# The patch embedding of a vision transformer block: two tiles on uncentred input weights, with the mean taken off behind the product

## The chip, the cores and the metric

The kernel runs on one core of a Trainium2 chip. The metric is the device time of one execution in microseconds (us); the time before is the median of 3 runs. Five engines matter: PE (matmul), DVE and ACT (elementwise work), POOL (small elementwise work) and SP, which here only issues DMAs. Each engine runs its own list of instructions in order and waits on semaphores. DMAs are also issued from ACT's list.

## The reference, cut to what matters

64 images of 96x96x3 become 36 patches each of 768 numbers, are normalised, multiplied by a 768x256 matrix, normalised again, and get a class token and positions (37 tokens per image). An attention block with 16 heads and a feed-forward block with product-key experts follow. The change touches the first lines, the patch embedding, and the preparation of constants.

```python
def _layernorm(x, w, b):
    mu  = mean(x);  var = mean((x - mu)**2)
    return (x - mu) * rsqrt(var + EPS) * w + b
y = _layernorm(patches, ln1_w, ln1_b)             # rows of 768
y = einsum('bnp,pd->bnd', y, lin_w) + lin_b       # 768 -> 256
y = _layernorm(y, ln2_w, ln2_b)
h = concat([cls_token, y]) + pos_embedding        # 37 tokens
h = h + attention(norm(h));  h = h + ffn(norm(h))
sim = einsum('btphn,hkpn->pbthk', (h @ Wq), keys) # inside ffn
```

Per row, the first normalisation and the product are `rstd * (x @ W - mu * colsum(W)) + ln1_b @ lin_w + lin_b`, with `W = ln1_w * lin_w` by rows and `colsum` the sum of W over its 768 rows. If the column means are first taken off W, giving Wc, this is `rstd * (x @ Wc) + ...`, and mu is not needed.

## The kernel before, in words

There are two blocks, one after the other. The first (to about 300 us) does the embedding and the attention in 22 tiles of 3 images (112 rows: 111 tokens and one spare). The second does the feed-forward part in 19 tiles of 128 tokens. Intermediate tokens go through DRAM. The change lies in the first block only.

The tiles are software-pipelined. `steps` (L57) calls each engine's `body` once per step; `has(k)` says whether tile t+k exists, and `body` handles several tiles at once, in a written order: tile t+3's input is split and its statistics taken, tile t+2 goes through `linear` and `embed`, tile t+1 gets its k, q, v, tile t its scores, tile t-1 its output. So in the first steps (t = -3, -2, -1) only the early parts run. Each engine keeps that order strictly: an instruction that waits holds up all that follows on its engine.

Matmuls of the embedding are done in a split form: x and W are each rounded to a high part (`xT_hi`, `lin_hi`, by ACT) and a remainder (`xT_lo`, `lin_lo`, by DVE), and three products per chunk of 128 are added (L1041 to L1043): 6 chunks, 18 matmuls, into `ps_l`. A product of two unrounded f32 operands shows as two instructions.

Setup before tile 0's product:

- SP issues, in this order: `xT` of tile 0, `lin_w`, `x` of tile 0, `xT` and `x` of tile 1, `wqf` and `keys`, the attention weights (`loads_a2`), four mask pieces, twelve loads of rows (`loads_rows`, pieces of 36, 1 and 37 rows), then tile 2's inputs (L516 to L532). ACT issues `ident`, `ln1_w`, `ln1_b` (`loads_lin`), the bias and `parity`. `w_a` counts all of `loads_a`, `loads_a2` and the mask; `w_lin` counts `lin_w` and `loads_lin`; `w_b` the rows.
- DVE multiplies `lin_w` by `ln1_w` (`fold_gain`, L642) when `w_lin` is complete.
- PE, at its first step, runs `prepare`: `column_means` (L939: a 128x128 matrix of 1/768 times `lin_f`, which leaves the column mean in every partition of `ps_m`), `bias_product` (L929: `ln1_b`, repeated to 112 columns by ACT, L918, times `lin_w`) and `fold_similarities` (L1027: 16 small products of `wqf` and `keys` with a contraction of 64, for the feed-forward block).
- DVE's `centre` takes the mean off (L650), ACT rounds (`round_weights`, L841), DVE forms the remainder (L655). Then DVE's `embed` of tile 0 runs `fold_bias`, which begins with `bf16_masks` (L660, L663; it waits for all of `w_a`), and only then y (L722).
- PE's `linear` of tile 0 waits for `lin_lo`.

After y of a tile, DVE takes its statistics, weighs it (`weigh`; for tile 0 after `positions`, L673, which waits for `w_b`), makes the tokens h (L751) and their statistics; POOL turns these into `rstd` and `shift` (L585 to L590); ACT writes the normalised tokens `hn` (L829); PE transposes them (L987), ACT copies the transposes to `hnT` (L856), and PE projects v, k, q.

SP, after tile 2's inputs, waits for `mask_ready` (L533), writes the mask into `diag` and `sum_lhs` with five DMAs, and then issues tile 3's inputs and 4 MB of weights for the second block (`loads_b`).

Of the kernel before, what the change touches and what calls it, by code (L numbers as in the profile page):

```python
# [47 lines left out]
EPS = 1e-5  # L48
BIG = 65536.0
# [30 lines left out]
def vit_tower(nc, I, out, h1_dram):  # L80
    with ExitStack() as ctx:
# [9 lines left out]
        ln1_w = sb("ln1_w", [128, KP])  # L91
        ln1_b = sb("ln1_b", [128, KP])
# [25 lines left out]
        rep_ready = sem("rep_ready")  # L118
# [3 lines left out]
        share_ready = sem("share_ready")  # L122
        col_mean_ps = sem("col_mean_ps")
        centred = sem("centred")
        lin_hi_ready = sem("lin_hi_ready")
        lin_lo_ready = sem("lin_lo_ready")
        simw_hi_ready = sem("simw_hi_ready")
        bias_ps = sem("bias_ps")
        pos_ready = sem("pos_ready")
        pos_zero = sem("pos_zero")  # L130
# [27 lines left out]
        with ExitStack() as cp:  # L158
            def sp_(name, shape, dt=F32):
                return cp.enter_context(nc.sbuf_tensor(name, shape, dt))  # L160

            lin_w = sp_("lin_w", [128, KP, D])
            lin_f = sp_("lin_f", [128, KP, D])
            lin_c = sp_("lin_c", [128, KP, D])
            mask_f = sp_("mask_f", [128, 2 * C + 2 * HB * C])
            wqf = sp_("wqf", [RET, 2 * PH, D])
            keys = sp_("keys", [RET, 2 * PH, NK])
            ln1_b_rep = sp_("ln1_b_rep", [128, KP, C])
            share = sp_("share", [128, 128])
# [185 lines left out]
        with ExitStack() as ca:  # L355
            def sa(name, shape, dt=F32):
# [61 lines left out]
            rstd1_ready = sem("rstd1_ready")  # L418
            rstd2_ready = sem("rstd2_ready")
# [34 lines left out]
            loads_lin = [  # L454
                (ident[:, :], I["ident"]), (ln1_w[:, :], I["ln1_w"]), (ln1_b[:, :], I["ln1_b"]),
            ]
            loads_a = [(lin_bias[:, :], I["lin_b"].to_broadcast([C, D])), (parity[:, :], I["parity"])]
            loads_a2 = [
                (wv[:, :, :], I["wv"]), (wk[:, :, :], I["wk"]), (wq[:, :, :], I["wq"]),
                (bk[:, :], I["bk"]), (bq[:, :], I["bq"]), (bv[:, :], I["bv"].to_broadcast([C, D])),  # L460
# [3 lines left out]
            loads_rows = []  # L464
            for g in range(G):
                loads_rows += [
                    (ln2_w[g * S + 1:(g + 1) * S, :], I["ln2_w"].to_broadcast([NP_, D])),
                    (pos_add[g * S + 1:(g + 1) * S, :], I["ln2_b"].to_broadcast([NP_, D])),
                    (pos_add[g * S:g * S + 1, :], I["cls"]),
                    (pos[g * S:(g + 1) * S, :], I["pos"]),  # L470
                ]
# [5 lines left out]
            n_loads_lin = 16 * (len(loads_lin) + 1)  # L477
# [4 lines left out]
            def _(sp):  # L482
# [42 lines left out]
                sp.wait_ge(mask_zero, 1)  # L525
                for dst, src in loads_mask:
                    sp.dma_start(dst, src).then_inc(w_a, 16)
                sp.wait_ge(pos_zero, 3)
                for dst, src in loads_rows:
                    sp.dma_start(dst, src).then_inc(w_b, 16)  # L530
# [16 lines left out]
            def _(pool):  # L547
                pool.memset(mask_f[:, :], 0.0).then_inc(mask_zero, 1)
                pool.memset(share[:, :], 1.0 / PD).then_inc(share_ready, 1)
                pool.memset(ln2_w[:, :], 0.0).then_inc(pos_zero, 1)  # L550
                pool.memset(pos_add[:, :], 0.0).then_inc(pos_zero, 1)
                pool.memset(pos[:, :], 0.0).then_inc(pos_zero, 1)
# [14 lines left out]
                def rstd_x(t, j, u):  # L567
# [3 lines left out]
                    make_rstd(0, t, mv1[:, u, 1:2], rstd[:, 0, u:u + 1], rstd1_ready)  # L571

# [58 lines left out]
            def _(dve):  # L631
# [6 lines left out]
                def fold_gain():  # L638

                    dve.wait_ge(w_lin, n_loads_lin)  # L640
                    for k in range(0, KP, KG):
                        dve.tensor_tensor(lin_f[:, k:k + KG, :], lin_w[:, k:k + KG, :],  # L642
                                          ln1_w[:, k:k + KG].unsqueeze(2).to_broadcast([128, KG, D]),
                                          ALU.mult).then_inc(fold_ready, 1)

# [898 lines left out]
```

## Time and profile before

| | us |
|---|---|
| median of 3 runs | 661.64 (661.11 to 662.29) |
| the profiled execution | 662.02, its span 660.2 |
| PE busy in the span | 624.2 (95%) |
| DVE busy | 555.0 (84%) |
| ACT busy | 386.7 (59%) |
| POOL busy | 232.7 (35%) |

The span runs from the first to the last instruction of the one profiled execution, and all times in the rows below count from its start. The granted clock says at which share of 2.4 GHz the chip let PE run. In a timeline row the number in brackets is how long the engine had stood idle before the instruction, with what ended that. Matmuls overlap, so the distance between two starts is what one costs, not its own duration.

### The profile page before, as it was taken

To read this page: it belongs to the slowest core of one execution; us is meant where nothing else is said; L and a number is where in the kernel's file an instruction comes from. 1 tells how busy PE (TensorE), PEld (TensorE's weight loads), DVE (VectorE), ACT (ScalarE), POOL (GpSimd) and SP (SyncE) were. 2 spreads that over 40 slices of the span, in tenths; PEclk is the share of its full clock that TensorE was granted. 3 is DMA by queue.
4 is the path that set the end of the run, shared out by engine and by line. 5 is a ranking of instruction groups with operands and counts; after the bars stand their busy time and mean duration, and the time that the engine had idled before them with its cause. 6 is when DMAs were issued, how large, how long until landed. Compare 5 with 4: busy or idle time off the path is not lost.

```text
span 660.2 us, 16531 instructions
## 1 busy us (share of the span) xinstructions
PE 624.2 (95%) x6320; PEld 565.5 (86%) x6320; DVE 555.0 (84%) x1157; ACT 386.7 (59%) x697; POOL 232.7 (35%) x431
## 2 busy tenths in 40 slices
PE   4799999999999999796999999999999999999977
PEld 3678888888888887686989999999999999999975
DVE  4476878888888888754999999999999999999994
ACT  2226353536353536527877777777777777777640
POOL 1155757565656566720222112122222221101110
PEclk9779999999999999898899999999999999999989
DMA  8472222121212111003333333444444433333430
GB/s 255 111 303 76 68 61 88 52 94 51 95 49 97 49 55 40 14 10 123 65 70 76 72 69 71 86 88 89 89 88 88 89 69 64 62 64 66 81 79 13
DMA packets 25683, 53.30 MB, mean 81 GB/s; under 512 B 3782, under 2 KB 14320, under 8 KB 24928
## 3 DMA queue, kind: packets, MB, share of 16 engines
q1 hardware_dynamic: 19744, 33.56, 15.9%
q0 software_dynamic: 5184, 18.88, 15.7%
q8 instruction: 32, 0.52, 0.3%
q10 hardware_dynamic: 704, 0.19, 0.2%
q14 instruction: 19, 0.16, 0.1%
HBM read 28.87 MB, written 4.85 MB: 51 GB/s over the span
## 4 chain that ended last, share of the span: by engine, by line
PE 51%; ACT 2%; DVE 1%; issue 1%; DVEq 0%; ACTq 0%
PE ps_o L1457 10%; PE ps_s L217 5%; PE ps_s L218 5%; PE ps_s L216 5%; PE ps_s L1446 5%; PE ps_yl L216 3%; PE ps_yl L218 3%; PE ps_yl L217 3%; PE ps_o L1431 3%; PE ps_o L1433 3%; PE ps_o L1432 3%; PE ps_x L259 1%; PE ps_x L260 1%; PE ps_x L261 1%; PE ps_x L248 1%
## 5 line engine op out<-in xcount | busy, mean ns | idle before, releaser
L1188 POOL DMA_DIRECT2D coef<-pair x36 | 31.8, 882 | 254.1 <-DVE pair L1252 214.3
L604 POOL TENSOR_TENSOR diag<-nident,mx 112x448 bf16<-112x448 f32 x88 | 85.0, 988 | 32.6 <-DVE mx L698 32.6
L1388 ACT ACTIVATE epair<-pair,neg_lse 128x1024 f32<-128x1024 f32 x76 | 81.2, 1141 | 17.8 <-DVE neg_lse L1231 17.8
L1239 DVE TENSOR_TENSOR pair<-sims 128x1024 f32<-128x1024 f32 x76 | 91.3, 1224 | 0.0
L1457 PE MATMUL ps_o<-up,wT 128*128 128x256 f32 x304 | 71.5, 390 | 5.0 <-DVE wT L1283 5.0
L865 ACT ACTIVATE kT<-ps_x,bk 128x112 f32<-128x112 f32 x44 | 13.2, 350 | 102.8 <-PE ps_x L1010 102.8
L1457 PEld LDWEIGHTS ps_o<-up,wT 128*128 128x128 f32 x304 | 59.4, 196 | 14.6 <-DVE wT L1283 5.5
L1341 ACT ACTIVATE gate<-ps_s,bg 128x256 f32<-128x256 f32 (+1 forms) x80 | 30.5, 469 | 53.6 <-PE ps_s L218 53.6
L698 DVE TENSOR_REDUCE mx<-ps_s 112x4 f32<-112x448 f32 x88 | 49.9, 610 | 3.3 <-PE ps_s L963 2.6
L216 PE MATMUL ps_yl<-hfT_hi,down_lo 128*128 128x256 f32 (+1 forms) x160 | 47.1, 294 | 5.4 <-ACT silu L1352 5.4
L1252 DVE SCALAR_TENSOR_TENSOR pair<-pair,best,epair 128x1024 f32<-128x1024 f32 x38 | 48.6, 1279 | 0.0
L1252 DVE SCALAR_TENSOR_TENSOR coef<-pair,best,epair 128x1024 f32<-128x1024 f32 x38 | 48.4, 1274 | 0.0
L216 PE MATMUL ps_s<-hfT_hi,wg_lo 128*128 128x256 f32 (+1 forms) x160 | 47.1, 294 | 0.0
L216 PE MATMUL ps_s<-hfT_hi,wu_lo 128*128 128x256 f32 (+1 forms) x160 | 45.9, 287 | 0.4 <-DVE wg_lo L772 0.4
L217 PE MATMUL ps_yl<-hfT_hi,down_hi 128*128 128x256 f32 (+1 forms) x160 | 46.0, 287 | 0.0
L218 PE MATMUL ps_yl<-hfT_lo,down_hi 128*128 128x256 f32 (+1 forms) x160 | 46.0, 287 | 0.0
L1041 PE MATMUL ps_yl<-lin_lo,xT_hi 128*112 128x256 f32 x132 | 40.5, 307 | 5.0 <-DVE xT_lo L734 5.0
L217 PE MATMUL ps_s<-hfT_hi,wg_hi 128*128 128x256 f32 (+1 forms) x160 | 44.5, 278 | 0.0
L218 PE MATMUL ps_s<-hfT_lo,wg_hi 128*128 128x256 f32 (+1 forms) x160 | 44.5, 278 | 0.0
L218 PE MATMUL ps_s<-hfT_lo,wu_hi 128*128 128x256 f32 (+1 forms) x160 | 44.4, 278 | 0.0
L217 PE MATMUL ps_s<-hfT_hi,wu_hi 128*128 128x256 f32 (+1 forms) x160 | 44.4, 278 | 0.0
L1431 PE MATMUL ps_o<-wd_lo,hid_hi 128*128 128x256 f32 x152 | 42.9, 283 | 0.7 <-DVE hr L1290 0.7
(153 smaller groups left out, 1946.5 us busy)
## 6 DMA issues: line engine op xcount, KB each, us to landing
coef<-pair POOLq DMA_DIRECT2D x36, 512.0 KB, 5.0
xT<-in_xT SPq DMA_DIRECT2D x22, 336.0 KB, 4.4
xin<-in_x SPq DMA_DIRECT2D x22, 336.0 KB, 4.7
hx<-h_dram SPq DMA_DIRECT2D x19, 128.0 KB, 3.8
hr<-h_dram SPq DMA_DIRECT2D x19, 128.0 KB, 3.4
h_dram<-h SPq DMA_DIRECT2D x21, 111.0 KB
out<-hr SPq DMA_DIRECT2D x18, 128.0 KB, 1.9
down<-in_down SPq DMA_DIRECT2D x1, 1024.0 KB, 7.7
```

What stands on the lines that cost most here:

```text
L216: pe.matmul(dst, w_lo[:, k, cols], hfT_hi[:, p % 2, k, 0:w], start=k == 0, stop=False)
L217: pe.matmul(dst, w_hi[:, k, cols], hfT_hi[:, p % 2, k, 0:w], start=False, stop=False)
L218: last = pe.matmul(dst, w_hi[:, k, cols], hfT_lo[:, p % 2, k, 0:w], start=False, stop=k == KD - 1)
L604: pool.tensor_tensor(diag[0:C, heads, :], nident[:, :].unsqueeze(1).to_broadcast([C, HB, C]), mx[:, heads].unsqueeze(2).to_broadcast([C, H ...
L698: dve.tensor_reduce(mx[:, b * HB:(b + 1) * HB], ps_s[0:C, b, 0:HB * C].rearrange("p (h k) -> p h k", h=HB), AX, ALU.max).then_inc(max_read ...
L1041: pe.matmul(ps_l[0:C, 0:D], xT_hi[:, k, :], lin_lo[:, k, :], start=k == 0, stop=False)
L1239: dve.tensor_tensor(pair[:, n, :, :], sims[:, t % 2, 0, n, 0:XR].unsqueeze(2).to_broadcast([128, XR, NK]), sims[:, t % 2, 1, n, :].unsquee ...
L1252: dve.scalar_tensor_tensor(dst, pair[:, n, :, :].rearrange("p a b -> p (a b)"), best[:, n, T8 - 1:T8], epair[:, n, :, :].rearrange("p a b ...
L1388: act.activation(epair[:, n, :, :], pair[:, n, :, :], ACT.Exp, bias=neg_lse[:, n:n + 1]).then_inc(q["epair_ready"], 1)
L1431: pe.matmul(ps_out[:, 0:D], hi, wd_lo[:, m, :], start=m == 0, stop=False)
L1446: i = pe.matmul(ps_g[:, m // 4, (m % 4) * 128:(m % 4 + 1) * 128], coef[:, half, m * 128:(m + 1) * 128], ident[:, :], start=half == 0 and m ...
L1457: i = pe.matmul(ps_out[:, 0:D], wT[:, m, :], up[:, m, :], start=False, stop=m == NE // 128 - 1)
```

## The change

The first two tiles (NU = 2) use W as it is after `fold_gain`, not centred: `first_hi` and `first_lo` are its rounded part and remainder. Their mean is taken off behind the product: y = rstd * ps_l - off, with off = colsum * (mean * rstd) - lin_bias. POOL makes mean * rstd (`mr`), DVE makes `off`, one more operation for each of the two tiles.

`column_means` and `bias_product` become one product, `row_products`: a 33-column stationary operand (`ln1_wb`: `ln1_w` in column 0, `ln1_b` in column 32, zeros between) against `lin_w`, straight from the loaded weights. ACT copies the resulting rows to SBUF (`copy_rows`), and PE spreads them over all partitions with two products of contraction 1 (`spread_rows`), issued after the first third of tile 0's `linear`. `fold_similarities` moves behind tile 0's `linear`, and its operands now lie in two halves of 64 partitions that are used in turn, each with its own pair of PSUM banks.

Centring for tiles 2 and later happens in the meantime: DVE's `centre` at the end of step -2, ACT's `round_centred` at the end of its step -2 (behind `round_simw`), DVE's `low_centred` in step -1, behind tile 0's `values`.

`bf16_masks` moves from in front of tile 0's y to behind its tokens. `split_xT` of tile 1 moves in front of `weigh`. PE's wait for the `diag` DMAs moves from `scores_for_max` to `shift`.

The loads: `ln1_w` and `ln1_b` come in one load of 128 rows of 792 bytes; `w_lin` counts two loads, not four; `ident`, `bk`, `bq` and the masks are issued by ACT; the twelve row loads become three of 112 rows, padded on the host; `wqf` and `keys` come ahead of tile 1's `xT`, the rows between tile 1's `xT` and `x`. Three POOL fills of row tiles and the one of `share` go; one of `ones_f` comes. ACT's copy L918 goes.

```diff
@@ loads
+            loads_a = [
+                (parity[:, :], I["parity"]), (bk[:, :], I["bk"]), (bq[:, :], I["bq"]), (ident[:, :], I["ident"]),
...
+            loads_rows = [(ln2_w[:, :], I["ln2_w"]), (pos_add[:, :], I["ln2_b_cls"]), (pos[:, :], I["pos"])]
+            n_loads_lin = 16 * 2
@@ SP
                 load_x(0, 0, 0)
-                load_xT(1, 0, 1)
-                load_x(1, 0, 1)
                 for dst, src in ((wqf[:, :, :], I["wqf"]), (keys[:, :, :], I["keys"])):
                     sp.dma_start(dst, src).then_inc(w_sim, 16)
+                load_xT(1, 0, 1)
+                for dst, src in loads_rows:
+                    sp.dma_start(dst, src).then_inc(w_b, 16)
+                load_x(1, 0, 1)
@@ POOL, rstd_x
+                    if not late(t, NU):
+                        pool.wait_ge(rstd1_ready, t + 1)
+                        pool.tensor_tensor(mr[:, t:t + 1], mv1[:, u, 0:1], rstd[:, 0, u:u + 1],
+                                           ALU.mult).then_inc(mr_ready, 1)
@@ DVE
+                def low_linear():
+                    for k in range(0, KP, KG):
+                        dve.wait_ge(first_hi_ready, k // KG + 1)
+                        dve.tensor_tensor(first_lo[:, k:k + KG, :], lin_f[:, k:k + KG, :], first_hi[:, k:k + KG, :],
+                                          ALU.subtract).then_inc(first_lo_ready, 1)
                 def centre():
...
+                        dve.scalar_tensor_tensor(lin_f[:, k:k + KG, :],
+                                                 colsum[:, :].unsqueeze(1).to_broadcast([128, KG, D]), -1.0 / PD,
+                                                 lin_f[:, k:k + KG, :], ALU.mult, ALU.add).then_inc(centred, 1)
                 def fold_bias():
-                    bf16_masks()
-                    dve.wait_ge(bias_ps, 1)
-                    dve.tensor_tensor(lin_bias[:, :], ps_o[0:C, 0:D], lin_bias[:, :], ALU.add).then_inc(bias_ready, 1)
+                    dve.wait_ge(spread_ps, 1)
+                    dve.tensor_copy(colsum[:, :], ps_m[:, 0:D]).then_inc(colsum_ready, 1)
+                    dve.wait_ge(w_bias, 16)
+                    dve.tensor_tensor(lin_bias[:, :], ps_y[0:C, 0:D], lin_bias[:, :], ALU.add).then_inc(bias_ready, 1)
                 def embed(t, j, u):
+                    if not late(t, NU):
+                        dve.wait_ge(mr_ready, t + 1)
...
+                        dve.scalar_tensor_tensor(off[:, :], colsum[0:C, :], mr[:, t:t + 1], lin_bias[:, :],
+                                                 ALU.mult, ALU.subtract).then_inc(off_ready, 1)
@@ DVE, body
                     if has(2):
-                        if not late(t2, 1):
-                            centre()
                         embed(*tile_at(j, u, 2))
...
+                    if has(2) and not has(1):
+                        split_xT(*tile_at(j, u, 3))
...
                         tokens(*tile_at(j, u, 2))
+                    if has(2) and not has(1):
+                        bf16_masks()
+                    if has(3) and (has(1) or not has(2)):
                         split_xT(*tile_at(j, u, 3))
+                    if has(3) and not has(2):
+                        low_linear()
...
                         values(*tile_at(j, u, 1))
+                    if has(1) and not has(0):
+                        low_centred()
...
                         aggregate(st1_ready, mv1, st1, mv1_ready, t3, u3)
+                    if has(3) and not has(2):
+                        fold_bias()
+                    if has(2) and not has(1):
+                        centre()
@@ ACT
+                act.dma_start(ln1_wb[:, :, :], I["ln1_wb"]).then_inc(w_lin, 16)
+                act.dma_start(lin_bias[:, :], I["lin_b"].to_broadcast([C, D])).then_inc(w_bias, 16)
                 for dst, src in loads_a:
                     act.dma_start(dst, src).then_inc(w_a, 16)
+                act.wait_ge(mask_zero, 1)
+                for dst, src in loads_mask:
+                    act.dma_start(dst, src).then_inc(w_a, 16)
@@ PE
+                def row_products():
+                    pe.wait_ge(w_lin, n_loads_lin)
                     for k in range(KP):
+                        i = pe.matmul(ps_o[0:QR + 1, 0:D], ln1_wb[:, k, :], lin_w[:, k, :],
+                def spread_rows():
+                    pe.wait_ge(rows_ready, 1)
+                    pe.wait_ge(ones_ready, 1)
+                    pe.matmul(ps_m[:, 0:D], ones_f[0:1, :], rows_sb[0:1, :], start=True, stop=True)
+                    pe.matmul(ps_y[0:C, 0:D], ones_f[QR:QR + 1, 0:C], rows_sb[QR:QR + 1, :],
+                              start=True, stop=True).then_inc(spread_ps, 1)
                 def linear(t, j, u):
+                    w_hi, w_lo = (lin_hi, lin_lo) if late(t, NU) else (first_hi, first_lo)
                     for k in range(KP):
+                        if not late(t, 1) and k == KG:
+                            spread_rows()
@@ PE, body
                         if not late(t2, 1):
-                            prepare(*tile_at(j, u, 2))
+                            row_products()
                         linear(*tile_at(j, u, 2))
+                        if not late(t2, 1):
+                            fold_similarities()
```

## Rows read from the trace of the kernel before

**Rows 1.** Three stretches: length, busy time by engine, granted clock, DMA share, GB/s

```profile
21.09:24.50 3.41, 3.11 (x16) 2.78 (x14) 0.44 (x2) 1.64 (x3) 0.00 (x0) 0.50 0.65 194
24.30:41.20 16.90, 11.27 (x60) 10.34 (x60) 9.68 (x24) 4.91 (x11) 5.80 (x17) 0.69 0.60 230
60.00:260.00 200.00, 199.75 (x2952) 168.59 (x2951) 170.01 (x342) 95.82 (x234) 127.15 (x234) 1.00 0.22 68
```

**Rows 2.** Timeline to tile 0's y: start, duration, engine, line, operation, [idle before]

```profile
1.21 0.42 SPq L517 DMA_DIRECT2D lin_w<-in_lin_w  x1
...
7.83 1.90 DVE L642 TENSOR_TENSOR lin_f<-lin_w,ln_w 128x512 f32<-128x512 f32 x3 [5.11 <-DMA ln_b<-in_ln_b]
...
8.66 5.46 PE L939 MATMUL ps_x<-lin_f,share 128*128 128x256 f32 x12 [8.66 <-DVE lin_f L642]
...
13.92 2.93 PE L929 MATMUL ps_o<-lin_w,ln_b_rep 128*112 128x256 f32 x12
14.16 1.88 DVE L650 TENSOR_TENSOR lin_c<-lin_f,ps_x 128x512 f32<-128x512 f32 x3 [2.50 <-PE ps_x L939]
...
14.88 1.82 ACT L841 ACTIVATE lin_hi<-lin_c 128x512 fp32r<-128x512 f32 x3 [5.64 <-DVE lin_c L650]
...
16.77 3.78 PE L1027 MATMUL ps_s<-keys,wqf 64*128 64x64 f32 x32
...
20.19 0.16 DVE L660 TENSOR_TENSOR bq_even_odd<-bq,parity 128x4 f32<-128x4 f32 x1 [2.34 <-DMA mask_f<-in_mask]
20.27 0.73 DVE L663 CAST mask_b<-mask_f 128x1120 bf16<-128x1120 f32 x1
...
24.31 0.48 DVE L722 SCALAR_TENSOR_TENSOR y<-ps_yl,rstd,lin_bias 112x256 f32<-112x256 f32 x1 [2.97 <-issue]
```

**Rows 3.** Timeline: tile 0's tokens, products of tiles 1 and 2, tile 4's input

```profile
26.34 0.42 DVE L673 TENSOR_TENSOR pos_add<-pos_add,pos 112x256 f32<-112x256 f32 x1 [0.87 <-DMA pos<-in_pos]
...
28.25 0.84 DVE L734 TENSOR_TENSOR xT_lo<-xT,xT_hi 128x672 fp32r<-128x672 f32 x1
29.01 0.17 DVE L679 BATCH_NORM_AGGREGATE mv<-st 112x2 f32<-112x6 f32 x1
...
29.15 0.56 PE L1041 MATMUL ps_yl<-lin_lo,xT_hi 128*112 128x256 f32 x1 [4.95 <-DVE xT_lo L734]
...
30.12 0.21 DVE L679 BATCH_NORM_AGGREGATE mv<-st 112x2 f32<-112x12 f32 x1
...
30.59 0.60 ACT L829 ACTIVATE hn<-h,shift,rstd 112x256 f32<-112x256 f32 x1 [5.53 <-POOL shift L590]
...
33.43 0.76 ACT L836 ACTIVATE xT_hi<-xT 128x672 fp32r<-128x672 f32 x1 [2.24 <-PE ps_yl L1043]
...
34.10 0.34 ACT L856 ACTIVATE hnT<-ps_yl 128x224 f32<-128x224 f32 x1
...
37.23 0.39 DVE L758 TENSOR_TENSOR v_eo<-ps_yl,bv 112x256 f32<-112x256 f32 x1
37.24 0.33 SPq L491 DMA_DIRECT2D xT<-in_xT  x1
...
38.91 0.35 PE L1041 MATMUL ps_yl<-lin_lo,xT_hi 128*112 128x256 f32 x1
...
41.30 0.48 DVE L722 SCALAR_TENSOR_TENSOR y<-ps_yl,rstd,lin_bias 112x256 f32<-112x256 f32 x1 [2.51 <-PE ps_yl L1043]
...
53.39 0.82 ACT L836 ACTIVATE xT_hi<-xT 128x672 fp32r<-128x672 f32 x1
```

**Rows 4.** DMAs: bytes moved in 40 slices of 20 to 40 us; three issues, us to landing

```profile
GB/s 29 88 213 359 297 252 198 26 28 24 23 25 25 22 27 8 0 0 0 0 0 0 160 246 415 373 325 431 311 344 426 377 426 377 426 410 393 442 377 459
...
lin_w<-in_lin_w SPq DMA_DIRECT2D x1, 768.0 KB, 5.3
...
xin<-in_x SPq DMA_DIRECT2D x1, 336.0 KB, 3.2
...
xT<-in_xT SPq DMA_DIRECT2D x1, 336.0 KB, 11.0
```

More of the change, by code:

```diff
@@ L839, in round_weights, with round_centred, copy_rows @@
                     for k in range(0, KP, KG):
+                        act.wait_ge(fold_ready, k // KG + 1)
+                        act.activation(first_hi[:, k:k + KG, :], lin_f[:, k:k + KG, :],
+                                       ACT.Copy).then_inc(first_hi_ready, 1)
+                def round_centred():
+                    for k in range(0, KP, KG):
                         act.wait_ge(centred, k // KG + 1)
-                        act.activation(lin_hi[:, k:k + KG, :], lin_c[:, k:k + KG, :],
+                        act.activation(lin_hi[:, k:k + KG, :], lin_f[:, k:k + KG, :],
                                        ACT.Copy).then_inc(lin_hi_ready, 1)
+                def copy_rows():
+                    act.wait_ge(rows_ps, 1)
+                    act.activation(rows_sb[:, :], ps_o[0:QR + 1, 0:D], ACT.Copy).then_inc(rows_ready, 1)
                 def round_wide(hi, w):
@@ L891, in body @@
                             round_weights()
+                            copy_rows()
+                        if has(2) and not has(1):
                             round_simw()
+                            round_centred()
                     if has(1):
@@ L990, in shift @@
                 def shift(t, j, u):
+                    if not late(t, 1):
+                        pe.wait_ge(mask_moved, 16 * (H // HB + 1))
                     for b in range(4):
@@ L1025, in fold_similarities @@
                     for k in range(KD):
[L1026 to L1028 removed]
+                        for n in range(PH):
+                            for e in range(2):
+                                half = slice(e * RET, (e + 1) * RET)
+                                i = pe.matmul(ps_s[:, KD * e + k, n * NK:(n + 1) * NK],
+                                              wqf[half, n, k * 128:(k + 1) * 128], keys[half, n, :],
+                                              start=True, stop=True)
                     i.then_inc(simw_ps, 1)
@@ L1493, in cols, with image_rows, token_rows, halves @@
         return np.ascontiguousarray(b.reshape(-1, 128).T)
+    def image_rows(w):
+        r = np.zeros((C, D), np.float32)
+        for g in range(G):
+            r[g * S:(g + 1) * S] = w
+        return r
+    def token_rows(first, other):
+        return image_rows(np.concatenate([first[None], np.tile(other, (NP_, 1))]))
+    def halves(w):
+        return np.ascontiguousarray(w.reshape(RET, 2, PH, -1).transpose(1, 0, 2, 3).reshape(2 * RET, PH, -1))
+    ln1_wb = np.zeros((128, KP, QR + 1), np.float32)
+    ln1_wb[:, :, 0] = cols(a["tok_ln1_w"])
+    ln1_wb[:, :, QR] = cols(a["tok_ln1_b"])
     n = IMG // P
```

132 lines of the change are left out of this document (52 added, 80 removed).

## The prediction

> **What bounds the kernel now.** Read the stretches first [rows 1]. From 60 to 260 us PE is busy 199.75 of 200 us at full clock: the tile loop is PE's, and the change leaves its instructions as they are. Between 24.3 and 41.2 us PE is busy only 11.3 of 16.9 us, at a granted clock of 0.69. So the start is a chain of waits in front of a loop bound by PE. What shortens that chain moves the loop and everything behind it forward; what only frees an engine in it is worth nothing. The question is by how much tile 0 comes earlier where the loop takes over, and whether something else is late there.
>
> Next the timeline of the setup [rows 2]. The chain reads: `ln_b` lands, `lin_f` at 7.83; the column means on PE 8.66 to 14.12; `lin_c` on DVE; `lin_hi` on ACT; remainders on DVE; and beside that the bias product and `fold_similarities` on PE to 20.5, the masks on DVE at 20.2 (they waited 2.34 us for a DMA); then tile 0's product and y at 24.31. Two things therefore end together at about 20.5: PE's queue of preparations (5.46 + 2.93 + 3.78 us, in front of `linear`), and the weights' centring.
>
> Then the timeline behind y [rows 3]: tokens of tile 0, its statistics at 29.01, `hn` at 30.59, `hnT` at 34.10, then v, k, q and tile 2's product at 38.91, from where PE is loaded. Last the DMAs [rows 4].
>
> **The change, part by part: y of tile 0.** Fold and row product now wait for `lin_w` and one load in front of ACT's list. `lin_w` was issued at 1.21 and took 5.3 us [rows 2, 4]: 6.5. ACT's first two loads grow from some 70 KB to 213 KB and share the engines with it; 143 KB more at about 360 GB/s (the better slices of rows 4) are 0.4 us. Start: 6.9.
>
> `row_products` is again 12 instructions of 256 columns. The column means, also the first work of PE, took 5.46 us, the bias product after them 2.93 [rows 2], so the two levels of the clock differ by nearly two, and a PE that has just begun runs at 1.2 GHz. I take 5.46: done at 12.4. Beside it DVE folds (1.90), ACT rounds (1.82), DVE splits the input (0.84) and forms remainders (about 1.9, as `lin_c`'s 1.88): by 11.3 at the latest for the last third, so `linear` does not wait. ACT issues ten DMAs before its first activation, at about 0.42 each as `lin_w`'s issue took, 4.2 us, still ahead of the fold.
>
> `linear` of tile 0 is 18 matmuls. At full clock they took 38.91 to 41.30, 2.4 us with the hand-over [rows 3]; at half that speed 4.8. In between sit the two spreading products, four instructions like those of the bias product, 2.93 / 12 = 0.24 each, 1.0 us. The copy of the rows by ACT (bound: `hnT`'s 0.34) lies beside the first third. I take full clock, since PE has then been busy for 5.5 us, as long as the column means lasted before the faster bias product. End: 12.4 + 2.4 + 1.0 = 15.8. On DVE, from the end of the spreading at 14.1: a copy and an addition (0.42 each, as `pos_add`) and `off` (0.48, as y) give 15.5; POOL's extra multiplication is done long before. y of tile 0: **15.8 instead of 24.31, 8.5 us earlier.**
>
> **From y to `hnT`.** Before: 34.10 - 24.31 = 9.79 [rows 2, 3]. Now: y to the statistics of h took 29.01 - 24.31 = 4.70. It loses the wait for the rows (0.87), keeps the input split (0.84, placed earlier), and gains the masks (0.16 + 0.73, overlapping: 0.8): 4.6. Then the input statistics as before, to 30.33 from 29.01: 1.3. New behind that: `centre`, 3 pieces. Below: 1.88 as `lin_c`; above: the 256-column y takes 0.48, so 512 columns at most 0.96, 2.9 in all. I take 1.9, because `lin_c` has the same width. ACT's rounding trails by one piece, 0.6, and only then may `hn` start, since `round_centred` precedes it on ACT: 4.6 + 1.3 + 1.9 + 0.6 = 8.4 behind y (before 30.59 - 24.31 = 6.3). Then `hn` 0.60 and tile 2's `xT_hi` 0.76: `hnT` at 9.8 behind y. So the added work fills the gap in which `hn` formerly waited, first for PE to finish tile 1's product, then behind `xT_hi`: the path costs nothing new. That cover is used up: each microsecond more in `centre` counts in full.
>
> PE has in that gap `fold_similarities` (3.78 at most at this clock) and tile 1's product (2.4 to 4.8): 15.8 + 3.8 + 4.8 = 24.4, against `hn` ready at 24.8. Hidden.
>
> **Waits that move.** `bf16_masks` holds DVE until `w_a` is complete, now ahead of the statistics of h, with `centre`, ACT's rounding and `hn` behind it. It is reached 28.25 - 24.31 - 0.87 + 0.84 = 3.9 us behind y, at 19.7. `w_a` was complete at 20.2, with the rows behind it in the queue; now 0.34 MB of rows come in front, about 1 us, while masks and biases go by ACT's queue. Bounds: 18.5 to 21.2. I take 19.7: no wait; the late end costs 1.5. PE's wait for `diag` goes to a later point; SP issues those DMAs at about the old time, long before the scores.
>
> `low_centred` (1.9) sits on DVE between `values` (37.23 + 0.39) and tile 2's input statistics. The first remainder is ready 0.7 behind `values`, before PE reaches tile 2's product at 38.91; the others come faster than PE uses them. But the statistics, hence `rstd` of tile 2, come 1.9 later, and y of tile 2 some 0.3 later than its product allows. I charge 0.3; upper end 1.9.
>
> SP's 4 MB for the second block follow the mask and so move less than the tiles. Tile 4's input behind them landed 37.24 + 11.0 = 48.2 and was used at 53.39 [rows 3, 4]: 5 us of cover, of which about 2 go. Nothing.
>
> **Rows in one load each.** Before, the twelve loads ended in a trickle: about 25 GB/s from 23.5 to 27.5 us, and `pos_add` waited for it to 26.34 [rows 3, 4]. 330 KB at 25 GB/s are 13.2 us, which is about the time from their issue to there. `xin`, a load of 112 rows and the same 336 KB, landed in 3.2 us. I take that for the new three together, so they are there by 14. `positions` wants them 26.34 - 0.87 - 24.31 + 0.84 = 2.0 behind y, at 17.8.
>
> The Trainium skill, "DMA: Bandwidth & Descriptors", section "Why a DMA increments its semaphore by 16 and not by 1", says that a DMA is split over the largest number of engines up to 16 that divides its slowest dimension: 37 rows use one engine, 112 use 16. By that the trickle is the 37-row loads and is gone; the trace agrees, with 25 GB/s against 336 KB in 3.2 us. It speaks against rival B below.
>
> **Sum.** 8.5 - 0.3 - 0.2 for the added semaphore hops (four of about 0.05) = 8.0. Against the profiled execution: 662.02 - 8.0 = 654.0; that run lies 0.38 above the median, so for the median 661.64 - 8.0 = **653.6**. Own range, with `centre` at its dear end (-1.0), `w_a` late (-1.5), against a clock that rises during the row product (+1.5): 651.8 to 656.0.
>
> **Rivals.** A: the clock stays low. Between 21.09 and 24.50 it was at half while PE was busy 3.11 of 3.41 us, just after `fold_similarities` [rows 1, 2]: being busy with narrow products did not keep it up. A 33-column product may not raise it. Then the 18 matmuls cost 4.8 and the spreading 2.0, y at 19.2, gain 5; and `fold_similarities` at 7.6 with tile 1's product 4.8 end at 31.6, against the 33.4 at which ACT had waited for that product before [rows 3]: gain 1.8 to 5, 656.6 to 659.8. For it: that stretch. Against: each matmul streams 256 columns without a gap, as the column means did before the clock rose.
>
> B: data late. If three loads of 112 rows also ran at 25 GB/s, 344 KB would be there 13.8 us after about 10, at 24, and `positions` would wait from 17.8: gain 8.0 - 6.2 = 1.8, 659.8. Against: `xin`.
>
> C: the start is not the path; a second chain (inputs, `w_a`) holds `hnT` at its old place: 661.6, no change. For it: `w_a` at 20.2 is in both kernels. Against: it leaves 8.4 - 4.0 = 4.4 us to `hn`, 25, where before it was 30.59.
>
> D, slower: the clock in the loop. All of 60 to 260 us ran at full clock [rows 1]. A half-speed stretch of 3.4 us in a PE-bound loop costs 1.7. If the loop, started in another phase and behind another pattern of idle time, falls to half clock more than four times (8.0 / 1.7 = 4.7), the kernel is slower; with seven, 661.64 - 8.0 + 12 = 666. Against: PE has no idle time there to set it off.
>
> **Chances.** Forecast 0.66, a greater gain (to 650.5) 0.05, A 0.12, B 0.08, C 0.05, D 0.04. About 0.2% (1.3 us) is what can be told from no change. Faster: forecast, greater gain, A and B, 0.90 (a fringe of A and B falls to same); same 0.06; slower 0.04. The range leaves out C, D and the slow halves of A and B: 651.3 to 658.8.
>
> **What would show it.** Right: y of tile 0 near 15.8, `hnT` near 25.6, tile 2's product near 30.9, and from there every distance as before. PE's idle time ahead of tile 0's work falls to 7 us. Wrong: a DVE wait over 1 us at the masks or at `pos_add` (B); `linear` of tile 0 with 0.21 us between starts (A); a gap at tile 2's product on `lin_lo` or at tile 2's y on `rstd`; half-clock stretches between 40 and 260 us (D). A gain at y that has shrunk by tile 2's product would mean the added DVE and ACT work is on the path.

## The result, and the profile after

The changed kernel took 657.72 us (median of 6 runs, 656.92 to 658.73) against 661.96 for the kernel before beside it (660.39 to 663.41): ratio 0.9938, interval 0.9920 to 0.9956, so 4.2 us gained where 8.0 were forecast. Two later comparisons gave 0.9925 [0.9899, 0.9951] and 0.9929 [0.9909, 0.9949], 5.0 and 4.7 us. The profiled execution has a span of 656.5 us (before 660.2).

The timeline of the changed kernel from the fold to tile 2's y (start, duration, engine, line, operation, [idle before and its releaser]):

```profile
7.92 1.90 DVE L640 TENSOR_TENSOR lin_f<-lin_w,ln_wb 128x512 f32<-128x512 f32 x3 [5.20 <-DMA lin_w<-in_lin_w]
...
7.94 5.33 PE L971 MATMUL ps_o<-lin_w,ln_wb 128*33 128x256 f32 x12 [7.94 <-DMA lin_w<-in_lin_w]
...
16.66 2.00 PE L1067 MATMUL ps_s<-keys,wqf 64*128 64x64 f32 x32
...
16.82 0.48 DVE L739 SCALAR_TENSOR_TENSOR y<-ps_yl,rstd,off 112x256 f32<-112x256 f32 x1 [0.28 <-PE ps_yl L1089]
...
18.66 0.42 DVE L683 TENSOR_TENSOR pos_add<-pos_add,pos 112x256 f32<-112x256 f32 x1
...
21.32 0.16 DVE L668 TENSOR_TENSOR bq_even_odd<-bq,parity 128x4 f32<-128x4 f32 x1 [0.67 <-DMA wo<-in_wo]
...
23.29 1.84 DVE L655 SCALAR_TENSOR_TENSOR lin_f<-colsum,lin_f 128x512 f32<-128x512 f32 x3
...
25.71 0.59 ACT L856 ACTIVATE hn<-h,shift,rstd 112x256 f32<-112x256 f32 x1
...
27.02 0.36 ACT L895 ACTIVATE hnT<-ps_yl 128x224 f32<-128x224 f32 x1
...
31.82 0.35 PE L1087 MATMUL ps_yl<-lin_lo,xT_hi 128*112 128x256 f32 x1
...
34.59 0.48 DVE L739 SCALAR_TENSOR_TENSOR y<-ps_yl,rstd,lin_bias 112x256 f32<-112x256 f32 x1 [1.00 <-POOL rstd L559]
```

Against [rows 2, 3]: y of tile 0 is at 16.82 (24.31 before), `hnT` at 27.02 (34.10), tile 2's product at 31.82 (38.91). The addition of the rows waits for nothing now, where it waited 0.87 us. DVE still waits at the masks, 0.67 us, and the transfer that ends this wait is `wo`, the last of the load group whose count the instruction waits for.

The DMA view of the changed kernel, 0 to 45 us in 40 slices (busy tenths, GB/s), and its `lin_w` (KB, us to landing):

```profile
DMA  0479999999999999999300058999999999994286
GB/s 0 62 214 385 294 249 336 263 350 353 222 187 198 262 307 301 265 305 259 108 2 4 6 69 316 409 408 422 408 408 422 422 378 423 374 365 112 55 283 132
...
lin_w<-in_lin_w SPq DMA_DIRECT2D x1, 768.0 KB, 6.7
```

The transfer engines are loaded without a break until about 21.4 us (19 slices of 1.125), just where `wo` lands; the trickle of 25 GB/s of [rows 4] is gone. `lin_w` takes 6.7 us instead of 5.3; in the second profile of the kernel before, below, it took 6.3. The same view of the kernel before, and SP's issues of tile 2's inputs, before and then after the change:

```profile
DMA  0479999799899999414970000003999999999999
GB/s 0 61 231 427 368 349 256 214 387 219 151 213 357 310 284 192 58 45 113 318 202 27 24 24 15 0 0 71 338 363 364 379 415 401 422 415 355 424 378 394
```

```profile
17.03 3.21 SPq L486 DMA_DIRECT2D xin<-in_x  x1
...
20.28 0.43 SPq L491 DMA_DIRECT2D xT<-in_xT  x1
```

```profile
13.35 0.31 SPq L487 DMA_DIRECT2D xin<-in_x  x1
...
13.71 0.43 SPq L492 DMA_DIRECT2D xT<-in_xT  x1
```

In the kernel before the load falls off at 18.0 us, and until 21.4 only 45 to 113 GB/s are moved. So the large weights are through by about then, and the wait at the masks is ended by the mask itself, at 20.19 [rows 2].

Three more stretches, of the kernel before and then of the changed one: from tile 0's first `row_max` to the first reciprocal, and from there to the nineteenth, 18 tiles later (length, busy time of PE, PEld, DVE, ACT, POOL, granted clock, DMA share, GB/s):

```profile
42.45:56.60 14.15, 13.73 (x165) 10.64 (x168) 10.07 (x21) 5.53 (x14) 8.68 (x15) 0.88 0.44 141
56.60:257.15 200.55, 200.30 (x2956) 168.90 (x2956) 170.47 (x344) 96.12 (x234) 127.59 (x235) 1.00 0.22 68
```

```profile
24.20:31.00 6.80, 4.21 (x15) 3.42 (x16) 5.47 (x13) 3.10 (x6) 2.86 (x6) 0.50 0.68 240
35.46:51.14 15.68, 15.28 (x165) 11.90 (x167) 10.05 (x23) 5.75 (x14) 8.68 (x15) 0.78 0.52 181
...
51.14:252.34 201.20, 200.94 (x2956) 169.21 (x2954) 170.51 (x343) 96.13 (x234) 127.63 (x235) 1.00 0.22 68
```

So the gain shrinks along the way: the first step of the loop is 1.53 us longer, at a granted clock of 0.78 instead of 0.88, and the 18 tiles behind it take 0.65 us longer at the same full clock (1.00, the level of 2.4 GHz). In a second profile of the kernel before these two take 14.16 and 200.78.

How far each profile stands ahead of the first profile of the kernel before, in us, at points of the run (differences of starts). **after**, **after_again** and **after_third** are one kernel; the last two columns are experiments below.

| point | forecast | after | after_again | after_third | mask_own | mask_pad |
|---|---|---|---|---|---|---|
| y of tile 0 | 8.5 | 7.49 | 8.66 | 8.06 | 8.77 | 7.59 |
| `hnT` of tile 0 | 8.5 | 7.08 | 6.66 | 6.37 | 9.30 | 7.97 |
| tile 2's product | 8.0 | 7.09 | 6.57 | 5.66 | 9.52 | 7.90 |
| tile 2's y | 8.0 | 6.71 | 6.29 | 5.53 | 8.75 | 7.59 |
| first reciprocal | 8.0 | 5.46 | 6.55 | 5.58 | 7.75 | 7.88 |
| nineteenth | 8.0 | 4.81 | 5.93 | 4.90 | 7.03 | 7.79 |
| last `wT` | 8.0 | 3.75 | 6.28 | 4.16 | 6.13 | 8.32 |

A second profile of the kernel before (**before_again**) stands 0.5 behind at y of tile 0, 0.9 behind at `hnT`, 0.3 ahead at the first reciprocal and 0.6 ahead at the last `wT`; so much of each column is chance. Its wait at the masks ends at 21.61, where the first profile has 20.19.

### The profile page after: what moved, and what is told of

Its sections match the earlier page's. It is cut to its first block, busy times and chain, and to the rows that moved or that the text cites. A ratio compares the mean times of both kernels' runs of the same rounds, so it can differ in the third digit from the quotient of the medians.

```text
span 656.5 us, 16516 instructions
## 1 busy us (share of the span) xinstructions
PE 621.2 (95%) x6312; PEld 559.7 (85%) x6312; DVE 560.3 (85%) x1163; ACT 388.5 (59%) x700; POOL 233.8 (36%) x430
## 4 chain that ended last, share of the span: by engine, by line
PE 51%; ACT 2%; DVE 1%; issue 1%; DVEq 0%; ACTq 0%
PE ps_o L1505 10%; PE ps_s L223 5%; PE ps_s L224 5%; PE ps_s L222 5%; PE ps_s L1494 5%; PE ps_yl L222 3%; PE ps_yl L224 3%; PE ps_yl L223 3%; PE ps_o L1479 3%; PE ps_o L1481 3%; PE ps_o L1480 3%; PE ps_x L265 1%; PE ps_x L266 1%; PE ps_x L267 1%; PE ps_x L254 1%
## 5 line engine op out<-in xcount | busy, mean ns | idle before, releaser
L911 ACT ACTIVATE pT<-ps_s 112x448 f32<-112x448 f32 x88 | 40.6, 558 | 6.2 <-PE ps_s L1032 6.2
```

Source lines behind the costliest of these rows:

```text
L911: i = act.activation(pT[:, b * HB:(b + 1) * HB, :], ps_s[0:C, b, 0:HB * C].rearrange("p (h q) -> p h q", h=HB), ACT.Exp, scale=float(DK) * ...
```

## The experiments

The theory, after the table: DVE's wait at the masks for `wo`, a second chain beside y, takes what an early y gives. Rivals: `lin_w` lands late because of a load put beside it; stretches at half clock; a slower loop.

**Both kernels again** (no edit), and the changed one a third time beside the last kernels.

> The kernel before, unchanged, for a second profile. In the first one the step of tile 1 (from the first row_max of tile 0 to the first reciprocal) took 14.15 us with one half-clock stretch of 3.4 us in it, 45.0 to 48.4; in the changed kernel it took 15.68 with a stretch of 6.8. Theory P (the length of the half-clock stretches is an accident of each execution): this profile shows other lengths, so that the step of tile 1, or the last two tiles of the first block, differ by 1 to 2 us from the first profile of the same kernel. Theory S (the loss belongs to the changed kernel): the same step takes 14.15 within 0.2 us and the last tiles 12.19 and 12.26 again.

> The changed kernel, unchanged, for a second profile and a tighter time. Theory P: the step of tile 1 and the end of the first block come out 1 to 2 us different from the first profile (15.68; 11.65 and 13.49), and the times spread over some 2 us. Theory S: both are within 0.2 us of the first profile, and the loop's intervals are again 11.11 and 11.24 by turns (11.11 and 11.18 in the kernel before). Time in both: 657.7, 4.2 below the kernel before.

> The changed kernel a third time, beside the two above. All theories: DVE waits for wo at the masks until 21.3 to 21.8, tile 2's product comes at 31.5 to 32.4, the odd loop intervals are 11.47 once and 11.24. What differs from the other two profiles is what is left to chance: the half-clock stretch in the step of tile 1 (step 14.2 to 15.7) and the last three intervals of the first block (33.8 to 36.0 in all).

Medians: 661.4 for the kernel before (one run; 662.17 over that comparison), 656.32 and 657.28 for the changed one. The profile of **after_again** at the masks, timeline:

```profile
15.65 0.48 DVE L739 SCALAR_TENSOR_TENSOR y<-ps_yl,rstd,off 112x256 f32<-112x256 f32 x1
...
21.75 0.16 DVE L668 TENSOR_TENSOR bq_even_odd<-bq,parity 128x4 f32<-128x4 f32 x1 [2.26 <-DMA wo<-in_wo]
...
32.34 0.35 PE L1087 MATMUL ps_yl<-lin_lo,xT_hi 128*112 128x256 f32 x1
```

y comes 1.17 us earlier than in **after**, and tile 2's product 0.52 later: from the masks on, `wo` sets the time and y does not. **after_third** waits 1.96, to 22.04. The two stretches of **after_again** behind that:

```profile
35.90:50.05 14.15, 13.73 (x165) 10.63 (x168) 10.07 (x22) 5.53 (x14) 8.68 (x15) 0.88 0.62 216
50.05:251.22 201.17, 200.92 (x2956) 169.07 (x2956) 170.46 (x343) 96.13 (x234) 127.56 (x235) 1.00 0.22 68
```

The same kernel's first step takes 14.15 at 0.88 here and 14.10 in **after_third**, as before the change: the 1.53 us of **after** belong to that execution, not to the kernel. The longer 18 tiles belong to the kernel: 201.20, 201.17 and 201.23, against 200.55 and 200.78 in the two profiles of the kernel before.

**linb_late**: the bias row's broadcast load goes behind the masks in ACT's list.

```diff
-                act.dma_start(lin_bias[:, :], I["lin_b"].to_broadcast([C, D])).then_inc(w_bias, 16)
                 for dst, src in loads_a:
...
+                act.dma_start(lin_bias[:, :], I["lin_b"].to_broadcast([C, D])).then_inc(w_bias, 16)
                 steps(act, body, NA, 3, 1)
```

> The changed kernel with one line moved: the load of lin_bias, a row repeated to 112 partitions, is issued last in ACT's list, not right behind the load in front. In the changed kernel lin_w landed at 7.9 us, not at 6.9 as predicted, and its packets took 285 ns each instead of 240, with the packets of lin_bias between them. Theory L (lin_bias holds lin_w up): lin_w lands at 6.5 to 6.9, y of tile 0 is 1.0 us earlier, at 15.8, and tile 2's product at 31.0; the time falls by up to 1. Rival (the order of ACT's loads is not what held it): lin_w lands at 7.9 again, time within 0.3 of the changed kernel.

657.54 us, ratio 0.9936 [0.9913, 0.9959]: no gain, and 1.2 us above **after_again** in the same comparison, with runs from 655.34 to 661.75 (the profiled one is the slowest). `lin_w` took 6.0 us, y of tile 0 came at 15.58, and the wait at the masks was 2.42. In **mask_own_linb** below, with the same edit, `lin_w` took 7.1: the bias load is not what holds it up. What does was not found; for the same bytes it took 5.3 to 7.1 us over all runs.

**fill_both**: matmuls without use keep PE busy while it would wait for tile 0's `hn`, and ahead of tile 0's scores.

```diff
+                                if not late(t, 1):
+                                    fill(4 if r == 0 else 2)
                                 pe.wait_ge(max_ready, 4 * t + r + 1)
...
+                def fill(n):
+                    for i in range(n):
+                        pe.matmul(ps_o[:, 0:D], first_hi[:, 0, 0:128], first_hi[:, 1, :], start=True, stop=True)
...
+                    if has(1) and not late(tile_at(j, u, 1)[0], 1):
+                        fill(40)
```

> The changed kernel with matmuls that serve nothing put into PE's waits: 40 of 128x128 on 256 columns before tile 0's transposes (PE stood idle 5.2 us there, 20.9 to 26.3), and 4, 2, 2, 2 before the four waits of tile 0's score products, in the step of tile 1. Theory C (the gain is lost to the clock: the granted clock falls after PE's idle stretches, at 24.2 and at 37.9): both half-clock stretches before 60 us go; v, k, q of tile 0 take 1.0 to 1.5 us less, the step of tile 1 takes 14.2 or less instead of 15.7, and the time falls by 1.5 to 3 us. Rival S (the later loss is not the clock): the fillers change the granted clock but the tile loop starts no earlier than 51.1 (first reciprocal) and the time stays within 0.5 or rises.

657.56 us, ratio 0.9939 [0.9915, 0.9962]. Stretches of its profile:

```profile
24.00:31.00 7.00, 5.29 (x39) 4.55 (x37) 5.67 (x14) 4.54 (x11) 3.06 (x7) 1.00 0.61 204
35.57:49.38 13.81, 13.36 (x172) 10.51 (x173) 10.06 (x23) 5.36 (x14) 8.68 (x15) 1.00 0.64 219
```

The granted clock is 1.00 where **after** had 0.50 and 0.78, and the first step is down to 13.81. That profile's span is 653.3, but it is the fastest of 12 runs, and their median lies 1.2 us above that of **after_again**, the same kernel without the fillers in the same comparison, where 1.5 to 3 us less were expected. So the half clock at the start does cost time in a profile, and holding it off did not lower the median; why not stays open.

**mask_own**: the masks and their biases count on a semaphore of their own, and `bf16_masks` waits for that alone, not for `wo` and the other weights.

```diff
-            n_loads_a = 16 * (len(loads_a) + len(loads_a2) + len(loads_mask))
+            n_loads_a = 16 * len(loads_a2)
+            n_loads_m = 16 * (len(loads_a) + len(loads_mask))
...
-                    dve.wait_ge(w_a, n_loads_a)
+                    dve.wait_ge(w_m, n_loads_m)
...
-                    act.dma_start(dst, src).then_inc(w_a, 16)
+                    act.dma_start(dst, src).then_inc(w_m, 16)
```

> The changed kernel, with the loads issued by ACT (parity, bk, bq, ident, masks) counted on a semaphore of their own, so that bf16_masks no longer waits for the attention weights on SP's queue; all transfers and all other waits stay. In three profiles of the changed kernel DVE stood at bf16_masks for wo until 21.3 to 21.8 us. Theory W (that wait, not y of tile 0, set when tile 0's tokens go on): the wait at the masks is gone, hn of tile 0 follows y of tile 0 by 8.4 to 9.0 us instead of 8.9 to 11.2, and tile 2's product starts at 30.3 to 31.2 instead of 31.8 to 32.3; the time falls by 0.7 to 2. Rival (the wait had cover: the next thing, x of tile 1 or the weights' rounding, is as late): the wait moves by a few instructions, and tile 2's product stays within 0.3 of 31.8.

655.8 us, ratio 0.9917 [0.9889, 0.9945]. The timeline of its profile:

```profile
15.54 0.48 DVE L741 SCALAR_TENSOR_TENSOR y<-ps_yl,rstd,off 112x256 f32<-112x256 f32 x1 [0.20 <-PE ps_yl L1091]
...
19.29 0.14 DVE L670 TENSOR_TENSOR bq_even_odd<-bq,parity 128x4 f32<-128x4 f32 x1
...
23.65 0.58 ACT L858 ACTIVATE hn<-h,shift,rstd 112x256 f32<-112x256 f32 x1
...
29.39 0.35 PE L1089 MATMUL ps_yl<-lin_lo,xT_hi 128*112 128x256 f32 x1
```

No wait is left. y to `hn` is 8.11 us (forecast 8.4; in the three profiles of the changed kernel 8.9 to 10.5), and the product is at 29.39, 2.4 to 3.9 earlier than there. Against **after**, 1.3 of the 2.4 are y itself (15.54, 16.82); with y where **after** has it, 16.80 and 16.72, **mask_own_linb** and **mask_pad** below have the product at 31.13 and 31.01, 0.7 and 0.8 earlier, about the 0.67 that **after** waited. In the profile the theory holds. The median is only 0.5 below that of **after_again** from another comparison, which the intervals don't tell apart; this profile lost 1.3 again in a first step of 15.44 us and 2.1 at the end of the first block (its last three tiles took 35.93 us, before 33.86).

**mask_own_linb**: both edits.

> The same with lin_bias also issued last in ACT's list. With lin_bias late alone lin_w landed 0.7 earlier, y of tile 0 came at 15.58, and the masks' wait took all of it (2.4 us). Theory W: with the wait gone the earlier y counts, tile 0's hn comes at 24.0 to 24.6 and tile 2's product at 29.5 to 30.3; the time is 1 to 2.5 below the changed kernel's. Rival: lin_bias now lands late for fold_bias (0.8 us wait in the run with it alone) and y gains nothing; time as with the masks' own semaphore alone.

654.81 us, ratio 0.9894 [0.9866, 0.9921]; no wait at the masks, first step 14.15. y came at 16.80, since `lin_w` took 7.1 and the row product 5.28, so `hn` at 24.90 and the product at 31.13 are later than expected. By the median this kernel, without the padding below, is as fast as **mask_pad**.

**dve_pad**: the clearing of `v_eo` in DVE's list is cut into eight instructions; the loop and what it does stay.

```diff
-                dve.memset(v_eo[:, :, :, :], 0.0).then_inc(heads_ready, 1)
+                for i in range(8):
+                    dve.memset(v_eo[:, i // 4, i % 4 * 2:i % 4 * 2 + 2, :], 0.0).then_inc(heads_ready, 1)
...
-                dve.wait_ge(heads_ready, 2)
+                dve.wait_ge(heads_ready, 9)
```

> The changed kernel with one fill on DVE at the very start cut into eight, so that all that follows on DVE stands seven instructions later in its list, its loop included; nothing else changes. In the kernel before, DVE's y at the start of each pass of the loop came 1.20 us after the instruction before it, in the changed kernel 1.55 once and 1.33 then, and the tile intervals over the loop's end went from 11.18 to 11.47 and 11.24, the same in two profiles. Theory K (the place of DVE's loop in its list of instructions sets what the jump costs): the odd intervals change, by 0.03 or more each, up or down. Rival (the interval follows from what the tiles do): 11.47 and 11.24 again.

One run, 656.31 us. What it was for shows in the profile. DVE's y in the loop, of the kernel before, of the changed one, and of this one, three rows each: the y of a pass over two tiles, the one at its middle, and the next pass's:

```profile
108.87 0.48 DVE L722 SCALAR_TENSOR_TENSOR y<-ps_yl,rstd,lin_bias 112x256 f32<-112x256 f32 x1 [1.00 <-POOL rstd L565]
...
119.99 0.48 DVE L722 SCALAR_TENSOR_TENSOR y<-ps_yl,rstd,lin_bias 112x256 f32<-112x256 f32 x1 [1.00 <-PE ps_yl L1043]
131.16 0.48 DVE L722 SCALAR_TENSOR_TENSOR y<-ps_yl,rstd,lin_bias 112x256 f32<-112x256 f32 x1 [1.00 <-POOL rstd L565]
```

```profile
103.71 0.48 DVE L739 SCALAR_TENSOR_TENSOR y<-ps_yl,rstd,lin_bias 112x256 f32<-112x256 f32 x1 [1.00 <-POOL rstd L559]
...
114.95 0.48 DVE L739 SCALAR_TENSOR_TENSOR y<-ps_yl,rstd,lin_bias 112x256 f32<-112x256 f32 x1 [1.13 <-PE ps_yl L1089]
126.06 0.48 DVE L739 SCALAR_TENSOR_TENSOR y<-ps_yl,rstd,lin_bias 112x256 f32<-112x256 f32 x1 [1.00 <-POOL rstd L559]
```

```profile
102.48 0.48 DVE L740 SCALAR_TENSOR_TENSOR y<-ps_yl,rstd,lin_bias 112x256 f32<-112x256 f32 x1 [1.00 <-POOL rstd L559]
...
113.61 0.48 DVE L740 SCALAR_TENSOR_TENSOR y<-ps_yl,rstd,lin_bias 112x256 f32<-112x256 f32 x1 [1.00 <-PE ps_yl L1090]
124.79 0.48 DVE L740 SCALAR_TENSOR_TENSOR y<-ps_yl,rstd,lin_bias 112x256 f32<-112x256 f32 x1 [1.00 <-POOL rstd L559]
```

The pass takes 22.29, 22.35 and 22.31 us; the y at its middle waits 1.00, 1.13 and 1.00. With one longer interval at about 92 us (11.57, from 81.02 to 92.59, in **after**; 11.21 in **dve_pad**) that makes the 0.6. The same stretch of 18 tiles in **dve_pad**:

```profile
50.16:250.75 200.59, 200.31 (x2956) 168.91 (x2956) 170.47 (x343) 96.32 (x234) 127.75 (x235) 1.00 0.22 68
```

It is back at 200.59 (before 200.55 and 200.78), by nothing but seven more instructions far ahead of the loop. All eight profiles of the changed kernel and its variants without the padding have 201.17 to 201.32, the three with it 200.58 to 200.64, though their waits and clocks ahead of the loop differ. So the place of DVE's loop in its instruction list costs 0.6 us in the profiles of the changed kernel; by which mechanism no run shows, and no median was taken of the padding alone.

**rows_pieces**: the rows of the positions and of the second norm again in pieces of 36, 37 and 1 rows, 18 loads.

```diff
-            loads_rows = [(ln2_w[:, :], I["ln2_w"]), (pos_add[:, :], I["ln2_b_cls"]), (pos[:, :], I["pos"])]
+            loads_rows = []
+            for g in range(G):
+                a, b = g * S, (g + 1) * S
+                loads_rows += [
+                    (ln2_w[a + 1:b, :], I["ln2_w"][a + 1:b, :]), (pos_add[a + 1:b, :], I["ln2_b_cls"][a + 1:b, :]),
+                    (pos_add[a:a + 1, :], I["ln2_b_cls"][a:a + 1, :]), (pos[a:b, :], I["pos"][a:b, :]),
...
```

> The changed kernel with the three row loads of 112 rows cut back into the pieces of 36, 37 and 1 rows of the kernel before (18 loads with the spare rows), at the place of the new ones in SP's list. It tells what the change of the loads is worth in the new order. Theory B (rows in such pieces move at about 25 GB/s): positions of tile 0 waits 5 us or more, until some 23 to 27 us, and tile 2's product comes 4 us or more later than 31.8. Rival (the order in the queue, not the shape, made them late before): no wait over 1 us at positions.

One run, 660.18 us. Its timeline at the two waits, and its rate from 0 to 45 us in 40 slices:

```profile
21.09 0.42 DVE L692 TENSOR_TENSOR pos_add<-pos_add,pos 112x256 f32<-112x256 f32 x1 [3.12 <-DMA pos<-in_pos]
25.70 0.16 DVE L677 TENSOR_TENSOR bq_even_odd<-bq,parity 128x4 f32<-128x4 f32 x1 [2.61 <-DMA wo<-in_wo]
```

```profile
GB/s 0 58 275 386 248 221 340 282 352 347 138 52 37 22 150 317 299 309 254 327 262 197 25 22 3 6 4 91 340 364 400 386 408 444 393 437 320 423 385 383
```

For three slices, 12.4 to 15.8 us, 22 to 52 GB/s were moved, where **after** moved 187 to 262; everything behind came late, the rows by 3.12 us, `wo` at 25.70. Tile 2's product came at 36.59, so the larger loads are worth 3.3 to 4.8 us by the three profiles of the changed kernel, once the rows stand ahead of the weights. It is their shape and their number together: with 15 more issues in its list, SP issued `wv` at 15.39 (5.96 in **after**), and the run does not part the two. The Trainium skill, "DMA: Bandwidth & Descriptors", section "Why a DMA increments its semaphore by 16 and not by 1", gives a load with a slowest dimension of 37 one engine, one of 112 sixteen; the trace agrees, with 22 to 52 GB/s against 187 to 262.

**mask_pad** (**mask_own** and **dve_pad** together) and **mask_pad_fill** (with the matmuls of **fill_both** too, 32 in the first group).

> Both remedies together: the masks' own semaphore (it brought tile 2's product from 31.8 to 29.4) and the cut fill at DVE's start (it brought the intervals over the loop's end from 11.47 and 11.24 to 11.20 and 11.17). Theory W with K: y of tile 0 at 15.5 to 16.8, tile 2's product at 29.4 to 30.6, odd loop intervals 11.16 to 11.20, and a time 1.2 to 2.5 below the changed kernel's. Rival (the two gains are within the spread of the half-clock stretches): the two rows as said, but a time within 0.7 of the changed kernel's.

> The same with the fillers in PE's waits (32 before tile 0's transposes; 4, 2, 2, 2 before tile 0's score products). Theory C (the half-clock stretches before 60 us are worth 1 to 2 us): none is left before 60 us, the step of tile 1 (first row_max to first reciprocal) takes 13.8 to 14.2 instead of 14.2 to 15.7, and the time is 0.5 to 1.5 below that without fillers. Rival (they only move the stretches, or PE is not what ends there): the stretches go and the time stays within 0.5, because the stretches at the end of the first block differ by as much.

**mask_pad**: 654.67 us, ratio 0.9894 [0.9872, 0.9915]. Beside it, **after_third** has 657.28, and all six runs of the one (653.51 to 656.02) lie below all six of the other (656.43 to 658.11): 2.6 us. It beats both kernels. Its y is at 16.72, its product at 31.01 (29.4 to 30.6 expected). Its stretches:

```profile
34.57:48.72 14.15, 13.73 (x165) 10.62 (x168) 10.07 (x22) 5.53 (x14) 8.68 (x15) 0.88 0.63 210
48.72:249.36 200.64, 200.38 (x2956) 168.96 (x2956) 170.47 (x343) 96.14 (x234) 127.63 (x235) 1.00 0.22 68
```

With both losses taken away each distance is as before: first step 14.15, 18 tiles 200.64, and the last column of the table stays near 8 throughout. **mask_pad_fill** has a median of 657.57 us, ratio 0.9923 [0.9893, 0.9953], 2.9 above **mask_pad**, where 0.5 to 1.5 less were expected. Its runs fall into two groups: 651.98 and 652.72, and four at 657.5 to 658.0; its profile (span 650.2, first step 13.81) is of the lower one. What parts the groups is open.

## Why the prediction was right or wrong

**The failed step is "I take 19.7: no wait; the late end costs 1.5"** (waits that move). DVE reached the masks 3.8 us behind y, as the sum said (3.9). But the load group was complete, by `wo`, only at 21.3, 21.7 and 22.0 us in the three profiles, at the late bound of 21.2 or beyond it. The sum started from 20.2, where the group was complete before, added "about 1 us" for 0.34 MB of rows, and let the masks' move to ACT's queue outweigh that. Yet 20.2 is the landing of the mask, in one execution (21.61 in **before_again**); the weights were through by about 18.0. By the slices, 5.4 MB were moved to 21.4 us in **after**, 4.5 MB to 18.0 before: 0.9 MB more, 3.4 us at 260 GB/s (mean of the last eight loaded slices). Of these 0.34 MB are the rows that the sum counted. Most of the rest must be of tile 2's inputs (0.69 MB), the only other large loads that SP had issued by then; the sum did not count them. SP issues them 3.7 and 6.6 us earlier now, with the row loads and masks out of its way. That is worked out from two profiles; no run takes either away, so why `wo` is late stays in part open.

What the wait does is shown. It was 0.7 to 2.3 us (charged: nothing; priced at 1.5), with `centre`, ACT's rounding and `hn` behind it; **after** itself stayed under the prediction's own sign of 1 us. That is rival C's second chain, in part: it did not hold `hnT` at its old place, but it took 0.4 to 2.0 us of y's gain by `hnT`, and in the profile of **mask_own**, without the wait, nothing of it was lost. So the gain that shrinks between y and tile 2's product, the prediction's last sign, came from the wait and not from the work that was added to DVE and ACT.

**Start: mis-sized by 0.7 to 1.2.** Fold and row product began at 7.9 (8.1 in **after_again**, 7.6 in **after_third**) instead of 6.9, as `lin_w` took 6.4 to 6.9 us; the kernel before alone took 5.3 and 6.3 for it. The cause was not found. In **after** this passes in full to y (16.82); in **after_again** a row product of 4.27 instead of 5.33 us made up for it, so that y hits the forecast there by luck (15.65); in **after_third** y is at 16.25.

**"From there every distance as before" failed in the loop**, by 0.4 to 0.7 us against the two profiles of the kernel before, which nothing in the profile of before announced (**dve_pad**). The rest of the shrinkage is no property of the kernel: the first step (15.68, 14.15 and 14.10 in three profiles of it) and the last three tiles of the first block (34.55, 33.81 and 35.78; before 33.86 twice) vary with stretches at half clock.

**Right.** y of tile 0 at 15.65 to 16.82 (15.8). Row product 5.33 (5.46). The path from y to `hnT` costs nothing new once the wait is gone: 9.3 in **mask_own**, 9.4 in **mask_pad** (9.8; before 9.79). Rows in time: `pos_add` waits for nothing, so rival B is out, and **rows_pieces** shows what it would have been. Tile 2's y waits 1.00 us for `rstd`, where 0.3 was charged for the delay of y; the gain falls by 0.38 there. Rival A is out in its mechanism: `linear` of tile 0 had 0.12 us between starts from its second third on (the first of them 0.21), where A's sign was 0.21 throughout. Rival D is out: the granted clock is 1.00 over the 18 tiles; the half clock between 40 and 51 us, its sign, is there in **after** (0.78 in the first step), but the kernel before has it too (0.88). The measured 657.72 lies above the prediction's own range (651.8 to 656.0; its terms add up to 652.1 to 656.1). The wider range to 658.8 holds it by luck: that room was for A and B, and neither happened. The 0.2 for four semaphore hops had no row behind it; one that can be read in **after**, from the end of `lin_bias` to `off`, took 0.11.

For **after**, the ledger from 8.5 down: start 1.0, mask wait and hand-overs 0.4, tile 2's y 0.4, first step 1.25, loop 0.65, end of the first block 0.7, second block 0.4, which leaves 3.7. Of these the masks and the loop recur in all three profiles, 1.05 here and up to 2.6 (**after_again**: 2.0 by `hnT`, 0.6 in the 18 tiles); `lin_w` is late in all three too, but y in two of them only; the first step and the end of the block, 1.95, belong to the execution. For the median, **mask_pad** against **after_third** puts the masks and the loop together at 2.6 us of the 3 to 3.8 that were missing; what each is worth in the median no comparison shows, and **mask_own_linb** reaches the same ratio without the padding. The gain of **mask_pad** on the kernel before is 7.0 us (0.0106 x 661.64; 5.6 to 8.5 by the interval), which holds the forecast of 8.0 too.

## What to carry to other kernels

Before counting a gain on one chain, follow the latest transfer of every group that a shared semaphore counts: an instruction that needs two small tiles waits for the last large one, and bytes put ahead of it or beside it move it, whichever queue issues them. See which transfer of the group is the last before the change and which after it. Give what is needed early a semaphore of its own. Take one kernel's profile two or three times before a microsecond in it is explained.

## What was not expected of the hardware

- Seven more instructions ahead of the loop on DVE changed the loop by 0.6 us over 18 tiles (201.17 to 201.32 in eight profiles without; 200.58 to 200.64 in three with).
- One kernel's first step took 15.68 or 14.15 us in two executions, by the length of a half-clock stretch in it (granted clock 0.78 and 0.88); 13.81 at 1.00.
- `fold_similarities`, 32 matmuls of 64x64 with the two halves of the partitions in turn, each half with its own PSUM banks, took 2.00 us; with one half throughout it took 3.78 [rows 2], at a granted clock of 1.00 in both. No run parts the halves from the banks.
- The same 768 KB of `lin_w` took 5.3 to 7.1 us to land.
